# Causal attention in 36 shared PSUM banks per step instead of 48

## The diff under test

On the diagonal, tiles 384 and 128 wide of one head share a bank, and the 256 wide tiles of two heads share a bank. A step then has 10 rounds and 36 banks for each kind. One exp takes a whole bank; the mask products of a bank's two diagonal squares are one product with a broadcast operand (still two per bank, one for each half of the keys); two 256-wide maxima tiles are one matmul. VectorE still reduces each tile by itself and frees the bank after the last one. The hooks move to rounds of the new numbering.

```diff
-B_BLOCKS = [(c, j) for c in range(2) for j in range(4 * c + 4)]
-A_BLOCKS = [(3, 0), (2, 0), (1, 0), (0, 0), (4, 0), (5, 0), (6, 0), (7, 0), (7, 1), (6, 1), (5, 1), (4, 1)]
+def score_blocks():
+    blocks = []
+    for c in range(2):
+        d = 4 * c
+        for j in range(d + 1):
+            blocks.append((c, [[(h, j, CW, 0)] for h in S_HEADS]))
+        blocks.append((c, [[(h, d + 1, 3 * P, 0), (h, d + 3, P, 3 * P)] for h in S_HEADS]))
+        blocks.append((c, [[(h, d + 2, 2 * P, 0), (h + 1, d + 2, 2 * P, 2 * P)] for h in (0, 2)]))
+    return blocks
+def max_blocks():
+    blocks = []
+    for half in range(2):
+        d = 4 * half
+        if half:
+            blocks += [[[(h, i, 0, CW, 0)] for h in A_HEADS] for i in range(4, TB)]
+        blocks.append([[(h, d + 3, half, CW, 0)] for h in A_HEADS])
+        blocks.append([[(h, d + 2, half, 3 * P, 0), (h, d, half, P, 3 * P)] for h in A_HEADS])
+        blocks.append([[(h, d + 1, half, 2 * P, 0), (h + 1, d + 1, half, 2 * P, 2 * P)] for h in (2, 0)])
+    return blocks
...
-BLOCK_ORDER = (("score", 0), ("max", 0), ("max", 1), ("score", 1), ("mask", 0), ("mask", 1), ("score", 2),
-               ("max", 2), ("mask", 2), ("sums", None), ("max", 3), ("score", 3), ("mask", 3))
+BLOCK_ORDER = (("score", 0), ("max", 1), ("mask", 0), ("mask", 1), ("score", 2), ("mask", 2), ("sums", None),
+               ("max", 3), ("mask", 3))
...
-                put("pe", s, k + 3, "yout", s, c)
-                put("dve", s, k + 4, "yout", s, c)
+                y, f = (3, 5 if s + 1 < STEPS else 4) if c == 0 else (2, 4)
+                put("pe", s, k + y, "yout", s, c)
+                put("dve", s, k + y + 1, "yout", s, c)
...
+                                dst = pb[:, blk % 2, h, :]
+                                if parts_of[-1][0] != h:
+                                    dst = pb[:, blk % 2, h:h + 2, 0:2 * P]
+                                    src = src.rearrange("p (h n) -> p h n", h=2)
-                                act.activation(pb[:, blk % 2, h, 0:w], s_bank(n)[:, 0:w], ACT.Exp,
-                                               scale=SCALE).then_inc(p_ready, 1)
+                                act.activation(dst, src, ACT.Exp, scale=SCALE).then_inc(p_ready, 1)
...
                     dve.wait_ge(a_full, n + 1)
...
+                    for h, i, half, w, at in parts_of:
+                        src = a_bank(n)[:, at:at + w]
+                        dst = mx[:, i, h, half:half + 1]
+                        if i * P < half * CW + w:
+                            ins = dve.tensor_tensor_reduce(out=src, in0=src, in1=mask_qk[:, CW - w:], scale=1.0,
+                                                           scalar=-3e38, op0=ALU.add, op1=ALU.max, accum_out=dst)
+                        else:
+                            ins = dve.tensor_reduce(dst, src, AX.X, ALU.max)
                     ins.then_inc(a_free, 1)
...
                 def mask(s, k, order):
...
-                        for a in range(2):
-                            ins = pe.matmul(s_bank(n)[:, a * 2 * SL:(a + 1) * 2 * SL], mask_kq[r, a, :], identb[r, r],
-                                            start=False, stop=True, skip_group_check=True)
+                    step = max(1, banks[order][-1][3] // P)
+                    parts_of = len(banks[order])
+                    out = s_bank(n)[:, :].rearrange("p (x n) -> p x n", n=P)[:, 0:step * (parts_of - 1) + 1:step, :]
+                    for a in range(2):
+                        eye = identb[r, r].unsqueeze(1).to_broadcast([2 * SL, parts_of, 2 * SL])
+                        ins = pe.matmul(out[:, :, a * 2 * SL:(a + 1) * 2 * SL], mask_kq[r, a, :], eye,
+                                        start=False, stop=True, skip_group_check=True)
+                    ins.then_inc(b_full, 1)
...
+                    if parts_of[-1][0] != h:
+                        dst = a_bank(n)[:, :].rearrange("p (h n) -> p h n", h=2)
+                        keys = kza[pair(h), 2 * (s % 2) + half, :, 0:w]
...
+                def both(s, k, kind, order):
+                    banks, others = B_BLOCKS[k][1], A_BLOCKS[k]
+                    for part in range(2):
+                        has = s >= 0 and order < len(banks) and part < len(banks[order])
+                        if kind == "score" and has:
+                            score(s, k, order, part)
+                        if s + 1 < STEPS and order < len(others) and part < len(others[order]) \
+                                and not (part and others[order][1][0] != others[order][0][0]):
+                            score_max(s + 1, k, order, part)
+                        if kind == "max" and has:
+                            score(s, k, order, part)
```

More of the change, by code:

```diff
@@ L52 @@
 R_B2, R_BP, R_S2, R_END = 0, 128, 256, 768
-B_BLOCKS = [(c, j) for c in range(2) for j in range(4 * c + 4)]
-A_BLOCKS = [(3, 0), (2, 0), (1, 0), (0, 0), (4, 0), (5, 0), (6, 0), (7, 0), (7, 1), (6, 1), (5, 1), (4, 1)]
-NBLK = len(B_BLOCKS)
-S_HEADS, A_HEADS = (0, 2, 1, 3), (2, 0, 3, 1)
-BLOCK_ORDER = (("score", 0), ("max", 0), ("max", 1), ("score", 1), ("mask", 0), ("mask", 1), ("score", 2),
-               ("max", 2), ("mask", 2), ("sums", None), ("max", 3), ("score", 3), ("mask", 3))
+S_HEADS, A_HEADS = (0, 2, 1, 3), (2, 0, 3, 1)
+def score_blocks():
[17 more added lines that the diff above has]
+    return blocks
+B_BLOCKS, A_BLOCKS = score_blocks(), max_blocks()
+NBLK = len(B_BLOCKS)
+BANKS_TO = [sum(len(banks) for _, banks in B_BLOCKS[:k]) for k in range(NBLK + 1)]
+NBANK = BANKS_TO[NBLK]
+LOW, C_LOW = 3, 7
+BLOCK_ORDER = (("score", 0), ("max", 1), ("mask", 0), ("mask", 1), ("score", 2), ("mask", 2), ("sums", None),
+               ("max", 3), ("mask", 3))
 S_DEEP, A_DEEP = 3, 3
@@ L66 @@
 POOL_FROM = 2
-PREP = (0, 1, 3, 5, 7, 9, 20, 32)
-PARTS = ((2, 3), (4, 5), (6, 7), (8, 9), (10, 11), (12, 14), (22, 23), (34, 35))
+PREP = (0, 1, 2, 4, 6, 7, 17, 27)
+PARTS = ((2, 3), (3, 4), (5, 6), (7, 7), (8, 9), (10, 11), (19, 20), (29, 30))
 QKV_ASIDE, KEYS_ASIDE = 6, 5
@@ L95, in schedule @@
         put("act", -1, 3, "alone", 0, 1, h)
-        put("act", -1, 7, "alone", 1, 1, h)
+        put("act", -1, 6, "alone", 1, 1, h)
     for s in range(-1, STEPS + 1):
         if s + 1 < STEPS:
-            for half, k in ((0, 4), (1, 12)):
+            for half, k in ((0, LOW), (1, NBLK)):
                 put("dve", s, k, "negate", s + 1, half)
@@ L104, in schedule @@
         if 0 <= s < STEPS:
-            for c, k in ((0, 4), (1, 12)):
+            for c, k in ((0, LOW), (1, NBLK)):
                 last = s == STEPS - 1 and c == 1
@@ L109, in schedule @@
                 put("act", s, k, "yraw", s, c)
-                put("pe", s, k + 3, "yout", s, c)
-                put("dve", s, k + 4, "yout", s, c)
+                y, f = (3, 5 if s + 1 < STEPS else 4) if c == 0 else (2, 4)
+                put("pe", s, k + y, "yout", s, c)
+                put("dve", s, k + y + 1, "yout", s, c)
                 if s % G == G - 1:
[L113 to L116, removed]
+                    put("pe", s, k + f, "final", s // G, c)
+                    put("act", s, k + f, "final", s // G, c)
+                    put("pe", s, k + f + 1, "project", s // G, c)
+                    put("dve", s, k + f + 2, "update", 4 * CAUSAL + 2 * (s // G) + c)
     for s in range(2, STEPS):
-        put("pool", s - 2, 7, "alone", s, 0)
+        put("pool", s - 2, C_LOW - 1, "alone", s, 0)
         put("pool", s - 1, 0, "alone", s, 1)
-    for L, k in ((20, 7), (21, 10)):
+    for L, k in ((20, 5), (21, 8)):
         put("dve", 4, k, "moments", L)
@@ L124, in schedule @@
     for engine in ("pe", "act", "dve"):
-        put(engine, 7, 2, "ln", 20)
+        put(engine, 7, 3, "ln", 20)
     put("pe", 7, 4, "route", 20)
@@ L130, in schedule @@
     for engine in ("pe", "act"):
-        put(engine, 7, 9, "weights", 20)
+        put(engine, 7, 8, "weights", 20)
     return at
@@ L388, in a_bank @@
         def a_bank(n):
-            return bank[1 + n % 5] if n < NBLK * GH else bank[1 + S_DEEP + n % A_DEEP]
+            return bank[1 + n % 5] if n < NBANK else bank[1 + S_DEEP + n % A_DEEP]
         def tok(c):
@@ L524, in alone @@
                 if s >= 2:
-                    pool.wait_ge(b_full, ((s - 2) * NBLK + (12 if half else 8)) * GH)
+                    pool.wait_ge(b_full, (s - 2) * NBANK + BANKS_TO[NBLK if half else C_LOW])
                 for h in range(GH):
@@ L540, in negate @@
                 else:
-                    pool.wait_ge(a_free, s * NBLK * GH + 4 * GH)
+                    pool.wait_ge(a_free, s * NBANK + BANKS_TO[LOW])
                     m = mx[:, t0:t0 + CT, :, 0]
@@ L814, in alone @@
                     if s >= 2:
-                        act.wait_ge(b_full, ((s - 2) * NBLK + (12 if half else 8)) * GH)
+                        act.wait_ge(b_full, (s - 2) * NBANK + BANKS_TO[NBLK if half else C_LOW])
```

(114 more changed lines are left out.)

## The program it belongs to

```python
x = x + 0.5 * _L0_ffn_ref(...)                  # dequantised FFN
x = x + _L0_attn_ref(...)                       # linear attention
x = x + 0.5 * _L0_ffn_ref(...)
x = x + 0.5 * _L1_ffn_ref(...)                  # 16 experts, top 2, and a shared one
x = x + _L1_attn_ref(_layernorm(x), w_qkv, w_proj)
x = x + 0.5 * _L1_ffn_ref(...)

def _L1_attn_ref(x, w_qkv, w_proj):             # B, T, C = 2, 1024, 128; H = 16, D = 8
    ...
    att = jnp.einsum('bhtd,bhsd->bhts', q, k) * scale
    att = jnp.where(jnp.tril(jnp.ones((T, T), dtype=bool)), att, jnp.finfo(att.dtype).min)
    att = jax.nn.softmax(att, axis=-1)
    y = jnp.einsum('bhts,bhsd->bhtd', att, v)
    return y.transpose(0, 2, 1, 3).reshape(B, T, C) @ w_proj
```

## The kernel as it stood

| | |
|---|---|
| time before, median of 3 runs | 659.27 us (655.61 to 662.6) |
| profiled execution, its own time | 658.66 us |
| its span | 656.9 us, mean granted clock 0.945 |
| TensorE matmul busy | 598.9 us, 91% |
| VectorE busy | 476.4 us, 73% |
| ScalarE busy | 348.0 us, 53% |
| GpSimd busy | 154.9 us, 24% |
| products with the values (L1615) | first start 284.3 us, last 547.2 us |

### Its profile

The page is one execution under the profiler, slowest core; times in us unless marked ns, Lnnn a source line. Parts: engine busy times, 40 slices in busy tenths (PEclk is TensorE's granted clock), DMA queues, the critical chain, the costliest instruction groups (busy, mean ns, idle before and its releaser), DMA issues. The chain is left out here.

```text
span 656.9 us, 12352 instructions
## 1 busy us (share of the span) xinstructions
PE 598.9 (91%) x4296; PEld 419.0 (64%) x4296; DVE 476.4 (73%) x1493; ACT 348.0 (53%) x713; POOL 154.9 (24%) x308
## 2 busy tenths in 40 slices
PE   2996799999989969999999999989999988999997
PEld 1885688878878856654545444535454536888987
DVE  5678866688776768878787886788888423876764
ACT  4864546322324544577767776666767773222221
POOL 7710532020033437703132121222110000000000
PEclk9998979999989995579999998998999997999999
DMA  8000000333322200000000000000000001233332
GB/s 295 5 1 0 1 1 0 100 94 118 114 68 93 69 1 1 0 1 1 2 1 1 1 3 0 1 2 1 1 1 1 2 0 67 98 122 120 117 123 73
DMA packets 18669, 27.98 MB, mean 43 GB/s; under 512 B 2984, under 2 KB 7208, under 8 KB 18608
## 3 DMA queue, kind: packets, MB, share of 16 engines
q1 hardware_dynamic: 17888, 25.85, 12.2%
q10 hardware_dynamic: 720, 1.34, 0.7%
HBM read 25.85 MB, written 1.33 MB: 41 GB/s over the span
## 5 line engine op out<-in xcount | busy, mean ns | idle before, releaser
L834 ACT ACTIVATE arena<-bank 128x512 f32<-128x512 f32 (+3 forms) x384 | 166.2, 496 | 70.6 <-PE bank L1670 47.9
L1692 PE MATMUL bank<-kza,qta 64*128 64x512 f32 (+3 forms) x384 | 139.7, 451 | 7.2 <-DVE work L1204 3.5
L1201 DVE CUSTOM_DVE_ANT_0 bank<-bank,mask_qk 128x512 f32<-128x512 f32 (+3 forms) x256 | 119.3, 519 | 32.0 <-PE bank L1692 31.6
L1658 PE MATMUL bank<-qtb,kza 64*128 64x512 f32 (+3 forms) x384 | 133.8, 416 | 4.2 <-ACT arena L834 2.1
L1692 PEld LDWEIGHTS bank<-kza,qta 64*128 64x128 f32 x384 | 66.0, 203 | 82.5 <-DVE work L1201 43.8
L764 ACT ACTIVATE work<-bank 128x512 f32<-128x512 f32 x80 | 47.8, 598 | 113.4 <-PE bank L1325 113.1
L1204 DVE TENSOR_REDUCE work<-bank 128x1 f32<-128x512 f32 x128 | 80.3, 683 | 18.4 <-PE bank L1692 18.3
L1127 DVE TENSOR_TENSOR work<-work,bank 128x512 f32<-128x512 f32 x80 | 54.8, 685 | 48.0 <-PE bank L1325 43.6
L1546 PE MATMUL bank<-dw,work 128*128 128x128 f32 x640 | 85.2, 277 | 0.9 <-DVE work L1131 0.9
L1546 PEld LDWEIGHTS bank<-dw,work 128*128 128x128 f32 x640 | 81.7, 192 | 5.2 <-issue 1.1
L1615 PE MATMUL bank<-arena 128*9 128x512 f32 (+3 forms) x768 | 83.0, 505 | 0.4 <-ACT arena L834 0.4
(11 more groups left out here) (190 smaller groups left out, 1052.3 us busy)
## 6 DMA issues: line engine op xcount, KB each, us to landing
kt<-cw_rows SPq DMA_DIRECT2D x160, 128.0 KB, 2.9
x<-x_in SPq DMA_DIRECT2D x4, 256.0 KB, 8.9
y_out<-x SPq DMA_DIRECT2D x4, 256.0 KB, 3.2
arena<-gw_in SPq DMA_DIRECT2D x1, 640.0 KB, 10.3
arena<-uw_in SPq DMA_DIRECT2D x1, 640.0 KB, 8.7
dw<-dw_in SPq DMA_DIRECT2D x1, 640.0 KB, 9.6
work<-q_in SPq DMA_DIRECT2D x2, 256.0 KB, 7.3
arena<-const_in ACTq DMA_DIRECT2D x1, 400.0 KB, 6.6
```

Of the source, the lines that this page charges most:

```text
L834: act.activation(pb[:, blk % 2, h, 0:w], s_bank(n)[:, 0:w], ACT.Exp, scale=SCALE).then_inc(p_ready, 1)
L1201: ins = dve.tensor_tensor_reduce(out=src, in0=src, in1=mask_qk[:, CW - w:], scale=1.0, scalar=-3e38, op0=ALU.add, op1=ALU.max, accum_out=dst)
L1658: ins = pe.matmul(s_bank(n)[:, 0:w], kz(s, h, j // CT)[pair(h), j % CT * P:(j % CT + 1) * P], qtb[pair(h), s % 2, (c + 1) * CW - w:(c + 1) ...
L1692: pe.matmul(a_bank(n)[:, 0:w], qta[pair(h), slot(b, g), i * P:(i + 1) * P], kz(s, h, half)[pair(h), 0:w], start=True, stop=True).then_inc( ...
```

## Measured

Faster: a run takes 4.6% less time than it did.

| | before | changed |
|---|---|---|
| median | 661.88 us, 10 runs (653.19 to 679.44) | 628.68 us, 10 runs (625.53 to 629.96) |
| profiled execution, its own time | 658.66 us | 626.73 us |
| its span | 656.9 us | 624.9 us |
| mean granted clock | 0.945 | 0.959 |
| TensorE busy, matmuls | 598.9 us, 4296 | 566.7 us, 4072 |

The ratio is 0.954, with a 95% interval of 0.9498 to 0.9582. It is taken over runs in the fast state alone, and the kernel before's median has slower ones in it, so it isn't the quotient of the medians.

What follows compares the result with a forecast made beforehand. Most of the attention stage's chain of waits was taken to be TensorE's. Savings of 1.3 us in each of seven steps, 9 us, plus 1 us in the last summed to 10 us: 649 us, range 637 to 661.

Steps and rivals of the forecast that it cites:

- Fewer handovers: Narrow part of each step with maxima: fewer rounds mean fewer handovers between engines, saving 0.5 us of 3.3 us of waits.
- 24 fewer mask products: TensorE in each step: 24 of 64 mask products go, 2.2 us at most, counted as 0.8 us since the rest are wider.
- 12 fewer exps: ScalarE in each step: 12 of 48 exps go, 2.0 us of its time, but it isn't the bound while maxima run.
- the last step: Attention's last step, without maxima, ScalarE busy 24.6 of 36 us behind TensorE's 32.3: 1 us more gained.
- The step ahead: Attention's step of maxima alone, ahead of the others: gains nothing.
- The way to a slower kernel: Late merged banks, a three-bank rotation short of work, transposes squeezed into fewer rounds: 1 us more a step, 667 us; slower 0.13.

## Review

### Why the prediction had the direction and missed the size

**The main cause.** The forecast was 649 us (637 to 661), 10 us faster; the median is 628.68 us, 33 us under the kernel before's 661.88. Most of the gain comes from narrow tiles sharing a PSUM bank, which is the unit that TensorE hands on and waits for. Three banks rotate for each kind of tile, so TensorE may be three banks ahead of ScalarE and three ahead of VectorE. With a tile of 128 columns in a bank that lead is 384 columns; with shared banks it is always three times 512. Put back into 36 shared banks, all 48 exps, 64 mask products and 48 maxima matmuls of a step still took 628.17 us. With ten rounds but every tile in its own bank the kernel took 653.88 us. The latter also issues the wide tiles of a round ahead of the narrow ones, where the changed kernel alternates them. The changed order isn't the gain by itself: kept, but with the maxima in banks of their own it took 664.35 us, with the scores in banks of their own 682.36 us. What the runs leave open is whether the price of a narrow bank is the short lead or its handover as such, since none gave narrow tiles a longer rotation.

How the lead acts is seen in one stretch of the two traces. Before the products with the values can start in a new half step, ScalarE must have finished the four exps of its first round and copied bank 7 out, and that takes some 4.03 us from the first score of that round in both kernels (341.07 to 345.10 us changed). What TensorE has issued by then differs. TensorE with ten rounds and nothing shared, then changed (start us, us, line, tile, count, idle before):

```profile
351.98 0.44 PE L1693 MATMUL bank<-qtb,kza 64*128 64x384 f32 x1
...
353.36 1.04 PE L1651 MATMUL bank<-arena 128*9 128x512 f32 x8 [0.30 <-ACT work L897]
354.33 0.44 PE L1734 MATMUL bank<-kza,qta 64*128 64x384 f32 x1
...
355.43 0.32 PE L1693 MATMUL bank<-qtb,kza 64*128 64x128 f32 x1 [0.25 <-ACT arena L868]
...
356.07 0.66 PE L1628 MATMUL bank<-identr,stm 128*128 128x128 f32 x4
```

```profile
343.72 0.44 PE L1695 MATMUL bank<-qtb,kza 64*128 64x384 f32 x1
...
345.10 1.05 PE L1653 MATMUL bank<-arena 128*9 128x512 f32 x8
346.08 0.44 PE L1739 MATMUL bank<-kza,qta 64*128 64x384 f32 x1
...
346.36 0.22 PE L1695 MATMUL bank<-qtb,kza 64*128 64x128 f32 x1
...
346.63 0.66 PE L1630 MATMUL bank<-identr,stm 128*128 128x128 f32 x4
```

From the first tile of the narrow round to the sums (the products with the values) it is 1.38 us in both, but in that time the changed kernel has issued three wide tiles and three narrow ones of each kind, the other one only the three wide ones. After the sums it needs 0.55 us (346.08 to 346.63) for what is left, the other one 1.74 us (354.33 to 356.07), with a wait for an exp among it. That is 1.2 us in one half step, of the 1.54 us by which the two kernels differ there (9.60 and 8.06 us from copy to copy). Nearly all the rest is in the next round, of the 256-wide tiles: 2.73 us with four banks of each kind (356.95 to 359.68), 2.36 us with two (347.52 to 349.88).

**"Fewer handovers, 0.5 us of the 3.3 us of waits."** This is the step that failed: of the 3.3 us a step that VectorE waited at the narrow masked tiles, fewer rounds were to save 0.5 us, and nothing was counted for a bank being handed on full. Merging rounds and banks together came to 3.45 us a step. "Two steps", from the ScalarE copy that ends the first half of step 1 to that of step 3, at full clock, took 64.56 us before and 57.66 us changed. About 0.9 us a step is from two rounds fewer, with the hooks moved (64.56 to 62.72 us in two steps, with nothing shared), and about 2.5 us from the shared banks in their order (62.72 to 57.70 us, with every instruction apart). Of the 3.3 us of waits 2.2 went, not 0.5 (16.3 to 5.1 us in five steps), and the wide tiles, which the change leaves alone, gave another 0.8 (14.2 to 10.1 us). TensorE's own short waits between tiles don't show as idle time, because the matmul in front is still in flight and counted as busy. TensorE looked 95% busy before (61.50 of 64.56 us), and that busy time fell by 5.7 us in two steps with as many matmuls of the same kinds (to 55.81 us, with every instruction apart in shared banks).

**"24 fewer mask products, 0.8 us a step."** Wrong: they are worth nothing. With the products apart again two steps took 57.65 us, as in the changed kernel (57.66). Their price came from a busy time per product of 93 ns, and busy time isn't time on the path.

**"12 fewer exps, but ScalarE isn't the bound."** Right for the steps with maxima: one exp for each tile again left two steps at 57.67 us, though ScalarE was busy 1.5 us longer. For the last step, which has no maxima, 1 us was counted, and it was 3.2 us (30.51 to 27.31 us). The exps are a small part of that: with every instruction apart in shared banks its second part took 19.72 us, where it was 20.58 us before and is 19.53 changed, and its first part 7.79 us, where it was 9.93 and is 7.78.

**"The step ahead, with maxima alone, gains nothing."** Right: the first weights of step 0's scores are loaded at 278.5 us, before at 278.7. The first half of step 0 behind it, at a mean granted clock of 0.71 changed and 0.72 before, gained only 0.2 us too (15.37 to 15.13 us), where the first halves of the next three steps, at full clock, gained 1.8 to 1.9 us; why is open.

**The way to a slower kernel: a merged bank is handed on late, and rounds of two banks leave the rotation short.** The opposite holds. A shared bank keeps the rotation supplied: the round of two banks is the shorter one, 2.36 us against 2.73. Without sharing, the same order of tiles makes the rotation run dry. From step 1 to step 2, at full clock, the changed kernel takes 29.64 us, with the maxima alone in banks of their own it is 32.32 us, with the scores alone 33.87 us; 33.08 us before.

**The clock was left out of the sum.** Some 6 of the 32 us between the two traces are stretches at a lower granted clock: 0.90 in the fourth step before, 1.00 in the changed kernel (35.83 and 30.12 us), and 0.96 against 1.00 in the unchanged stage behind (109.3 and 106.4 us). Runs of the kernel before spread with their clock: 652.8 us at 0.952, 665.6 us at 0.935, 681.6 us at 0.906. The ten runs of the changed kernel lie between 0.956 and 0.962. That a tighter stream of matmuls keeps the clock up fits this, and so do the runs with one kind of tile in banks of its own (0.928 to 0.946, and 0.907 to 0.929). But one more run of the changed kernel was at 0.938 and took 637.04 us, two of four with the mask products apart were at 0.936 and 0.941, and no run set the clock apart from the stream, so it isn't shown. The Trainium skill, in TensorE: Matmul & The Clock Gate, section "A second HAM failure mode: psum-queue depth-cycling", tells of a kernel whose small idle times between groups of matmuls, as it cycles through PSUM banks, make the clock switch between its two levels. The traces here show the switching (the kernel with score tiles apart has half steps with a mean granted clock of 0.65), but not that small idle times bring it about.

### What to carry to other kernels

Count the lead of a rotation in work, not in buffers: three banks with narrow tiles in them are a short lead, and the fourth tile has to wait. Put tiles that are narrow side by side into one buffer and signal once; how many instructions fill or drain it mattered nothing here. The Trainium skill advises in Perfetto Trace Analysis, section "Matmuls", to rotate independent groups of matmuls through different PSUM banks, so that one is emptied while the next is filled; this case shows a limit of that, since the rotation with fuller banks and fewer turns was the faster one (628.17 against 653.88 us). And a stretch in which TensorE looks 95% busy (61.50 of 64.56 us) could still be shortened by a tenth, to 57.70 us, with as many matmuls: compare kernels by the distance between two fixed events at the same clock.

### What the runs showed of the hardware

The busy time of one and the same instruction depends on what stands beside it. Here are 128 mask products of 64 columns in two steps, in the kernel before and then in the changed kernel with the mask products of each tile by themselves:

```profile
L1670 PE MATMUL bank<-identb,mask_kq 64*128 64x64 bf16 x128 | 11.8, 195 | 0.0
```

```profile
L1710 PE MATMUL bank<-identb,mask_kq 64*128 64x64 bf16 x128 | 7.4, 193 | 0.0
```

Each takes 0.19 us by itself, and what they add up to differs by 4.4 us, as more of them overlap in the second.

The granted clock can fall right behind a stretch in which TensorE is hardly idle. With the score tiles in banks of their own TensorE was busy 21.08 of the 22.53 us from 367.17 to 389.70 us, at full clock, and then the clock fell. The same half step one step earlier, at full clock, and across the fall:

```profile
356.76:367.17 10.41, 9.21 (x90) 4.97 (x88) 6.85 (x30) 6.94 (x20) 3.79 (x10) 1.00 0.01 2
388.90:403.58 14.68, 13.66 (x95) 7.20 (x90) 7.74 (x32) 7.12 (x19) 3.78 (x10) 0.65 0.01 2
```

A mean of 0.65 says that more than half of the stretch ran at 1.2 GHz rather than 2.4, and it made 14.68 us out of 10.41. In the half step at full clock TensorE was idle for 1.2 us in all, the longest wait being 0.73 us.
